# An edge order padded to whole tiles instead of pairs of tiles, and a first sum that adds every tile's product by itself

## The edit

For `d` = 0 an owner is padded to whole tiles. `NT0` is the tile count that this needs: 1,616 tiles, 202 steps. The exchange and the first sum use it, `to_runs` fills what is left with padding keys. In the first sum a bank now holds one tile's product, and each of the eight tiles of a step is added by itself, through the same four banks. The order by source and the second sum stay in pairs. The loops are rewritten for a count of steps that four doesn't divide.

```diff
+        self.NT0 = -(-((self.E + self.NO * (P - 1)) // P) // (2 * self.G)) * 2 * self.G
...
-                link(nc.vector.tensor_scalar(sti[:], st[:, 4, :], float(2 * P - 1), None, ALU.add))
-                link(nc.vector.tensor_scalar(sti[:], sti[:], 8, None, ALU.logical_shift_right))
-                link(nc.vector.tensor_scalar(st[:, 1, :], sti[:], 2.0, None, ALU.mult))
+                link(nc.vector.tensor_scalar(sti[:], st[:, 4, :], float((1 + d) * P - 1), None, ALU.add))
+                link(nc.vector.tensor_scalar(sti[:], sti[:], 7 + d, None, ALU.logical_shift_right))
+                link(nc.vector.tensor_scalar(st[:, 1, :], sti[:], float(1 + d), None, ALU.mult))
...
-    NS = NT // G                                   # exchange
+    NS = S.NT0 // G
...
-    NT, H, NB = S.NT, S.H, S.NB                    # to_runs
+    NT, H, NB = S.NT if d else S.NT0, S.H, S.NB
...
-    NS = NT // G                                   # aggregate
+    NS = (NT if d else S.NT0) // G
-    HG = G // 2
+    PER = 2 if d else 1
+    HG = G // PER
-    SETS = 1 if bys is not None else 2
-    pS = [s2.pb(f"pS{n}") for n in range(SETS * HG)]
+    BANKS = 4 if bys is not None else 8
+    pS = [s2.pb(f"pS{n}") for n in range(BANKS)]
+    ROUNDS, REST = (NS - SKIP) // 4, (NS - SKIP) % 4
...
             for t in range(G):
-                if t % 2 == 0:
-                    pe.wait_ge(s_add, n * HG + t // 2 + 1)
-                last = nc.tensor.matmul(pS[j % SETS * HG + t // 2][:, 0:AW], oh[h][:, t, :], row[j][:, t, :],
-                                        start=(t % 2 == 0), stop=(t % 2 == 1))
-                if t % 2:
+                if t % PER == 0:
+                    pe.wait_ge(s_add, n * HG + t // PER + 1)
+                last = nc.tensor.matmul(pS[(j * HG + t // PER) % BANKS][:, 0:AW], oh[h][:, t, :], row[j][:, t, :],
+                                        start=(t % PER == 0), stop=(t % PER == PER - 1))
+                if t % PER == PER - 1:
                     last.then_inc(s_p, 1)
...
             for q in range(HG):
                 dve.wait_ge(s_p, (n + 1) * HG + q + 1)
-                dve.wait_ge(s_add, n * HG + SETS * HG + q)
-                o = total[:, bass.ds(tiles[2 * q] * AW, AW)]
-                nc.vector.tensor_tensor(o, o, pS[j % SETS * HG + q][:, 0:AW], ALU.add).then_inc(s_add, 1)
+                dve.wait_ge(s_add, n * HG + BANKS + q)
+                o = total[:, bass.ds(tiles[PER * q] * AW, AW)]
+                nc.vector.tensor_tensor(o, o, pS[(j * HG + q) % BANKS][:, 0:AW], ALU.add).then_inc(s_add, 1)
```

More of the change, by code:

```diff
@@ L1324, in to_runs @@
     lo_i = s.sb("lo_i", [P, NT], I32)
+    lo = k.lo[:, 0:NT]
     keyT = s.sb("keyT", [P, NK, P])
@@ L1339, in _ @@
         if load is not None:
-            sp.dma_start(crd[:], load).then_inc(s_r, 16)
+            sp.dma_start(crd[:, 0:NT, :], load[:, 0:NT, :]).then_inc(s_r, 16)
         for n, bs in enumerate(keyed):
@@ L1357, in _ @@
             nc.vector.memset(att[:, NT:NB * 32, :], 0.0)
-        nc.vector.tensor_copy(key[:, 0:NT], crd[:, :, H]).then_inc(s_key, 1)
-        nc.vector.tensor_copy(att[:, 0:NT, :], crd[:, :, 0:H]).then_inc(s_sp, 1)
+        nc.vector.tensor_copy(key[:, 0:NT], crd[:, 0:NT, H]).then_inc(s_key, 1)
+        nc.vector.tensor_copy(att[:, 0:NT, :], crd[:, 0:NT, 0:H]).then_inc(s_sp, 1)
         link, _ = chain(dve, s_dve)
-        link(nc.vector.tensor_copy(lo_i[:], crd[:, :, H]))
+        link(nc.vector.tensor_copy(lo_i[:], crd[:, 0:NT, H]))
         link(nc.vector.tensor_scalar(lo_i[:], lo_i[:], P - 1, None, ALU.bitwise_and))
-        link(nc.vector.tensor_scalar(k.lo[:], crd[:, :, H], 0.0, PAD_LO, ALU.is_lt, ALU.mult))
-        nc.vector.tensor_tensor(k.lo[:], k.lo[:], lo_i[:], ALU.add)
+        link(nc.vector.tensor_scalar(lo, crd[:, 0:NT, H], 0.0, PAD_LO, ALU.is_lt, ALU.mult))
+        nc.vector.tensor_tensor(lo, lo, lo_i[:], ALU.add)
     @block.tensor
@@ L1463, in rounds @@
                 step(4 * i + j, j, i, 4)
-        for j in range(4):
-            step(NS - 4 + j, j, NS // 4 - 1, 3 - j)
+        last = 4 + NS % 4
+        for j in range(last):
+            step(NS - last + j, j % 4, NS // 4 - 1 + j // 4, last - 1 - j)
     def load(eng, n, j):
@@ L1473, in _, with send @@
             last_slot = nc.gpsimd.to_reg(P * S.NT - 1)
-            with pool.Fori(0, (NS - SKIP) // 4) as i:
+            def send(j, i):
+                pool.wait_ge(s_pb[j], 16 * (i + 1))
+                pool.sem_inc(s_turn, 1)
+                for t in range(S.LATER):
+                    forward(nc, S, pb[j], t, bys, last_slot).then_inc(s_sc[j], 16)
+            with pool.Fori(0, ROUNDS) as i:
                 for j in range(4):
[L1476 to L1479, removed]
+                    send(j, i)
+            for j in range(REST):
+                send(j, ROUNDS)
         else:
@@ L1491, in _, with fetch @@
         if bys is not None:
-            with sp.Fori(0, (NS - SKIP) // 4) as i:
+            def fetch(n, j, i):
+                sp.wait_ge(s_sc[j], 16 * S.LATER * i)
+                sp.dma_start(pb[j][:], mid[:, bass.ds((n + SKIP) * G + S.NOW, S.LATER), :]).then_inc(s_pb[j], 16)
+            with sp.Fori(0, ROUNDS) as i:
                 for j in range(4):
-                    sp.wait_ge(s_sc[j], 16 * S.LATER * i)
-                    sp.dma_start(pb[j][:], mid[:, bass.ds((4 * i + j + SKIP) * G + S.NOW, S.LATER), :]).then_inc(s_pb[j], 16)
+                    fetch(4 * i + j, j, i)
+            for j in range(REST):
+                fetch(4 * ROUNDS + j, j, ROUNDS)
             v = bys.rearrange("(p c) f -> p c f", p=P)
             for j in range(4):
-                sp.wait_ge(s_sc[j], 16 * S.LATER * ((NS - SKIP) // 4))
+                sp.wait_ge(s_sc[j], 16 * S.LATER * (ROUNDS + (j < REST)))
             for a in range(0, NT, NT // 8):
@@ L1548, in _ @@
         nc.vector.memset(den[:], 0.0).then_inc(s_p, HG)
-        nc.vector.memset(total[:], 0.0).then_inc(s_add, SETS * HG)
+        nc.vector.memset(total[:], 0.0).then_inc(s_add, BANKS)
         def weigh(n, j, i):
@@ L1576, in _ @@
         rounds(dve, step)
-        dve.wait_ge(s_add, NS * HG + SETS * HG)
+        dve.wait_ge(s_add, NS * HG + BANKS)
         link, _ = chain(dve, s_den)
```

## The program it belongs to

```python
K, Q, V = typed_linear(x, Wk, bk, type), typed_linear(x, Wq, bq, type), typed_linear(x, Wv, bv, type)
e0, e1, e2 = (time_emb(edge_attr[:, c], w_time, b_time) for c in range(3))
att,   v   = edge_msgs(K[src], Q[dst], V[src], e1, e2)
att_i, v_i = edge_msgs(K[dst], Q[src], V[dst], e2, e1)
att, att_i = seg_softmax(att, dst, n), seg_softmax(att_i, src, n)   # over a node's edges
res   = concat([v   * att  , e0])
res_i = concat([v_i * att_i, e0])
agg = segment_sum(res, dst, n) + segment_sum(res_i, src, n)
y = typed_linear(concat([agg, agg]), Wa, ba, type) + x
out = layernorm(x + layernorm(y) * gamma[type] + beta[type])
```

## Where the time went without the edit

| | |
|---|---|
| time, median of 3 runs | 8857.46 us (8854.8 to 8870.17) |
| the profiled execution's own time, and its span | 8845.89 us, 8843.9 us |
| busy TensorE, VectorE, ScalarE, GpSimd | 5906.1, 6465.4, 4500.5, 5580.8 us |
| first and last forward of the exchange start at | 2973.1 and 5879.1 us |
| first and last forward in the first sum start at | 6126.0 and 7358.5 us |
| first and last addition of the first sum start at | 6132.8 and 7327.9 us |
| first and last addition of the second sum start at | 7667.9 and 8444.2 us |

### Profiler output for the unedited kernel

One profiled execution on the slowest core, in us unless ns is written; L12 is line 12 of the kernel. 1 busy time (PEld: TensorE's weight loads), 2 busy tenths in 40 slices (PEclk: granted clock), 3 DMA queues, 4 the chain that ended last, 5 costly groups with the idle time before them and its releaser, 6 DMA issues. The chain is left out here.

```text
span 8843.9 us, 129742 instructions
## 1 busy us (share of the span) xinstructions
PE 5906.1 (67%) x30544; PEld 3832.5 (43%) x30545; DVE 6465.4 (73%) x13966; ACT 4500.5 (51%) x13471; POOL 5580.8 (63%) x5544
## 2 busy tenths in 40 slices
PE   4796666666665577776777777732777771399947
PEld 2594444444443233333333333312555551377724
DVE  2698999999997577777777777745666662788854
ACT  0003444444443466666666666632666661499933
POOL 6505777777776577777777777746777772133324
PEclk7655555555555788888888888866999985699965
DMA  5203000000000799999999999886999999599951
GB/s 165 80 0 125 3 3 3 3 3 3 3 3 3 252 295 293 295 294 296 293 292 295 294 295 294 293 234 207 393 389 387 389 388 81 159 280 280 280 176 51
DMA packets 1375394, 1740.24 MB, mean 197 GB/s; under 512 B 411295, under 2 KB 1178253, under 8 KB 1374829
## 3 DMA queue, kind: packets, MB, share of 16 engines
q1 hardware_dynamic: 873758, 827.37, 30.6%
q0 software_dynamic: 255392, 657.59, 23.3%
q10 hardware_dynamic: 246064, 253.61, 8.4%
HBM read 1092.74 MB, written 683.17 MB: 201 GB/s over the span
## 5 line engine op out<-in xcount | busy, mean ns | idle before, releaser
L813 POOL DMA_INDIRECT recs<-place_rec,place_addr x1568 | 1610.7, 1027 | 863.4 <-issue 515.5
L1104 PE MATMUL exch_pG<-exch_tab,exch_ohT 128*128 x3328 | 1632.4, 643 | 565.9 <-ACT exch_kc L1019 552.7
L964 POOL DMA_INDIRECT exch_row<-table,exch_of x1664 | 1587.9, 954 | 562.4 <-issue 514.6
L1521 PE MATMUL sum_pS<-sum_row,sum_oh 128*128 128x260 f32 x6656 | 1649.6, 405 | 359.2 <-DVE edge_acc L1569 325.2
L1521 PEld LDWEIGHTS sum_pS<-sum_row,sum_oh 128*128 128x128 f32 x6656 | 1294.6, 199 | 713.9 <-DVE edge_acc L1569 400.1
L1104 PEld LDWEIGHTS exch_pG<-exch_tab,exch_ohT 128*128 128x128 f32 x3328 | 720.3, 227 | 1447.0 <-issue 1446.9
L1174 POOL DMA_INDIRECT bys<-sum_pb x960 | 941.0, 980 | 339.0 <-issue 282.9
L1537 ACT ACTIVATE sum_off<-kept_ramp,sum_neg 128x128 f32<-128x128 f32 x3328 | 1014.3, 387 | 0.0
L704 PE MATMUL place_pB<-place_rows,sort_sel 64*128 64x512 bf16 x784 | 464.9, 593 | 657.4 <-DVE place_junk L776 657.2
L776 DVE SCALAR_TENSOR_TENSOR place_junk<-place_pB,place_own_g,sort_tri 128x128 bf16<-128x128 f32 x3136 | 879.3, 345 | 15.7 <-issue 15.7
L1174 POOL DMA_INDIRECT bys<-exch_pb x624 | 622.7, 998 | 251.8 <-issue 185.3
(11 more groups left out here) (279 smaller groups left out, 11420.8 us busy)
## 6 DMA issues: line engine op xcount, KB each, us to landing
spill<-exch_row SPq DMA_DIRECT2D x208, 1024.0 KB, 5.3
sum_row<-bys SPq DMA_DIRECT2D x208, 1024.0 KB
sum_row<-spill ACTq DMA_DIRECT2D x206, 1024.0 KB
mid<-exch_pb SPq DMA_DIRECT2D x208, 660.0 KB
sum_pb<-mid SPq DMA_DIRECT2D x192, 660.0 KB
exch_row<-table,exch_of POOLq DMA_INDIRECT x1664
recs<-place_rec,place_addr POOLq DMA_INDIRECT x1568
bys<-sum_pb POOLq DMA_INDIRECT x960
```

Source lines behind the costliest of these rows:

```text
L813: nc.gpsimd.indirect_dma_start(recs, bass.IndirectOffsetOnAxis(addr[:, par, 0, t:t + 1], 0), rec[:, par, t, :], None, bounds_check=last_sl ...
L964: nc.gpsimd.indirect_dma_start(row[q][:, t, TD:TD + S.TW], None, table, bass.IndirectOffsetOnAxis(of[q][:, t:t + 1], 0)).then_inc(s_row[q] ...
L1104: nc.tensor.matmul(pG[t % 3][:, 0:GW], ohT[ring(j, 2)][:, t, :], flat[:, bass.ds(tiles[t] * GW, GW)], start=True, stop=True).then_inc(s_ga ...
L1521: last = nc.tensor.matmul(pS[j % SETS * HG + t // 2][:, 0:AW], oh[h][:, t, :], row[j][:, t, :], start=(t % 2 == 0), stop=(t % 2 == 1))
```

## A guess before measuring

GpSimd's indirect transfers were taken to set the pace in the exchange and first sum: 8857 - 84 (exchange) - 39 (first sum's forwards) = 8734 us, plus 4 us for busier memory, gives 8738 us, between 8710 and 8770.

## Measured

Change in run time: -0.97%.

The changed kernel takes 8772.85 us (median of 8 runs, 8763.71 to 8780.08), the kernel before 8860.78 us beside it (8 runs, 8842.47 to 8870.17): a ratio of 0.9903, 95% interval 0.9892 to 0.9914. It is faster, by 88 us. The forecast was 8738 us, between 8710 and 8770 us, so about a quarter of the forecast saving of 119 us is missing.

A forecast was written before the change was run, and what follows sets the result against it.

The forecast's parts named there:

- The six steps taken out of the exchange: Exchange: going from 208 to 202 steps, each 14.0 us of GpSimd's gathers and forwards, was to save 84 us.
- GpSimd's row of transfers: Exchange: eight gathers of 1.26 us and three forwards of 1.30 us make GpSimd's step 14.0 us; nothing else is longer.
- a step of padding pays the same: Exchange: a step of padding was taken to cost as much as any other step, 14.0 us.
- The forwards in the first sum: First sum: 192 steps with five forwards of 1.29 us become 186; 30 fewer forwards save 39 us.
- The step that failed: First sum: VectorE may end some 60 us after GpSimd, falling into its 154 us idle gap before the scores arrive.
- VectorE's step: First sum: one weighing and eight additions, 5.4 us busy, about 6.3 us with 0.11 us idle before each addition.
- The way to the other side: First sum: four banks make additions wait for their products, 12.2 us a step, time near 9,840 us; slower given 0.03.

## Afterwards

### Why the direction was right and the size was not

**What made the kernel faster.** The six steps taken out of the exchange. With the exchange alone back at 208 steps, all else as changed, the kernel took 8871.85 us against 8772.85, and 8860.78 for the kernel before. In the trace of the changed kernel the last forward of the exchange starts at 5791.9 us instead of 5879.1: 87 us, where the forecast had 84, from eight gathers of 1.26 us and three forwards of 1.30 us in each step. That GpSimd's row of transfers sets the pace of the steady steps was read rightly. That a step of padding pays the same was not: it cost 17 us when put back. That 87 comes so near to 84 is in part luck. The last gather starts 5854.7 - 5754.9 = 99.8 us sooner, since two waits of GpSimd near the end, 9.1 and 8.2 us in the kernel before, went with the six steps; but the last forward now follows the last gather by 37.0 us in place of 24.4, which gives 12.6 us back.

**The forwards in the first sum.** Thirty fewer were to save 39 us. The first starts 89 us sooner and the last 134 us sooner than before, so the stage's row of forwards shrank by 45 us. Right, too, but the kernel did not keep them.

**The step that failed.** The prediction said that VectorE, with eight additions of a step in place of four, would end some 60 us behind GpSimd's forwards, and that this fell into a gap that costs nothing, the 154 us in which VectorE waits for the scores to be read back. VectorE did end inside that gap: 40 us of it were left. But the gap was not of fixed length, and the lateness was not 60 us but 137. The gap's length is that of a DMA read-back of 213,000 pieces of 20 bytes, and a later VectorE means that row loads of the sum go on through most of it. From its first issue to the copy of the keys the read-back took 186.7 us instead of 135.7. Those 51 us are the loss. The first forward of the sum came 89 us sooner and the forwards shrank by 45; the read-back was issued 3 us less early than that and took 51 us longer: 89 + 45 - 3 - 51 = 80 us, which is what the keys' copy shows. The timed runs are 88 us apart; the 8 us between lie inside their scatter (8842.47 to 8870.17 us for the kernel before) and are not traced.

That the row loads do this is shown three ways. With the first sum adding pairs again, in the new order, the read-back took 135.7 us and the kernel 8722.72 us. With all additions kept and only the last 24 steps' row loads cut to an eighth, the read-back took 105.0 us from its first issue to its last, in place of 151.3, and the kernel 8734.76 us. With the read-back held until the rows were in, it took 136.2 us by itself, and the kernel 8833.44 us. The rival, that something in the order by whole tiles makes the read-back longer, is out: in that order it had its old length twice.

How they share can be read from the rows: 1601 pieces a microsecond alone, 909 beside the row loads. 110 us of sharing therefore move what 100010/1601 = 62 us would move alone, which accounts for 48 of the 51 us. The Trainium skill, page "DMA: Bandwidth & Descriptors", section "Queues, rings and completion order", states that each DMA engine takes turns between the queues that have work for it, a packet at a time. This trace agrees in kind, with both queues moving and the first at 57% of its rate; how the turns are dealt is not shown here.

**Why VectorE was so late.** VectorE's step was forecast at 6.3 us and measured 6.53: before an addition it idles 132.1/856 = 0.15 us on average and 0.21 us in the first half of a step, where 0.11 had been taken over from the additions of pairs. Over 202 steps that is 0.23 x 202 = 46 us. The forwards took 1187 us from the first start to the last where 1209 were forecast, another 22. So the sum's last addition came 137 us behind the last forward and not 60, and the row loads lay beside the read-back that much longer, some 110 us: the last is issued 7335.8 - 7229.5 = 106 us after the read-back's first transfer. With a lateness of 60 us it would have been some 33 us, and the read-back longer by 33 x (1 - 909/1601) = 14 us, an estimate from the two rates. By it about 14 us of the 51 come from taking the gap for fixed at the forecast lateness, and 37 from the lateness that was missed; with the 14 alone the time would have been near 8736 us, inside the forecast range. What part of the 0.21 us is the wait for TensorE's product and what part the wait for the addition before was not tried apart.

**The way to the other side.** The strongest case against the forecast was that with four banks each addition would wait for its own product, 12.2 us a step. It did not happen: four banks were enough to keep the step at 6.53 us, and TensorE waited for additions (157.2 us in 700).

### What to carry to other kernels

Idle time behind a DMA transfer is slack for an engine only as far as that engine's lateness brings no other traffic into the transfer's time. When a slower engine is to be hidden in such a gap, ask which loads it drags along, and price the gap's transfer at its shared rate: here 57% of its own. Transfers of a few bytes a piece deserve that question first: this one, alone, kept the DMA engines at a busy share of 90% or more with 32 GB/s. And padding is worth counting in steps, at no less than the pace of the engine that issues them: here 14.0 us for a steady step, and 17 for one of padding.

### What was not expected of the hardware

Steps of pure padding were not cheaper than others but dearer: the six put back cost 17 us each against 14.0, with the DMA engines at a share of 1.01 and 208 GB/s where steady steps show 0.90 and 292 GB/s. GpSimd issued their transfers hardly slower than others; 10.6 and 8.8 us went into two waits ahead of such steps, and the trace does not show for what. All gathers of such a step read the same source row, since a padding record names row 0; that this is the reason is only argued, and no run changed the row.

The output stage, which the change does not touch, took 371 to 393 us from the store of the sums to the end in six profiled executions, one of each kernel here. In the three at 371 us TensorE's mean granted clock over the stage was 0.58, in the other three, at 376 to 393 us, 0.54 to 0.57. Whether the execution or the kernel decides this, one profile of each does not tell, and so a difference of 20 us in this stage says nothing yet.
